# The node stage of a graph network in a longer software pipeline, with 172 features cut as 128 + 44

**Trace summary.** The page is one execution under the profiler, slowest core; times in us unless marked ns, Lnnn a source line. Parts: engine busy times, 40 slices in busy tenths (PEclk is TensorE's granted clock), DMA queues, the critical chain, the costliest instruction groups (busy, mean ns, idle before and its releaser), DMA issues.

```text
span 546.3 us, 15688 instructions
## 1 busy us (share of the span) xinstructions
PE 497.5 (91%) x5282; PEld 376.0 (69%) x5282; DVE 389.6 (71%) x1123; ACT 342.8 (63%) x636; POOL 125.0 (23%) x196
## 2 busy tenths in 40 slices
PE   0499999999999999999999999999589999999983
PEld 0387888887878787878787888888465555556541
DVE  4577787877777777787778777777666666766653
ACT  0276666666666666666666666666266877788752
POOL 5622020202020202020202000000034544455441
PEclk9999999999999999999999999999789999999997
DMA  3726322212131313130313133130000100010001
GB/s 100 224 53 181 114 76 68 76 51 93 36 100 33 104 32 111 32 112 32 112 32 112 32 97 109 32 97 0 2 1 14 32 20 21 19 39 21 19 20 38
DMA packets 41081, 34.10 MB, mean 62 GB/s; under 512 B 3647, under 2 KB 39291, under 8 KB 41059
## 3 DMA queue, kind: packets, MB, share of 16 engines
q1 hardware_dynamic: 40203, 33.56, 20.3%
q10 hardware_dynamic: 856, 0.27, 0.2%
HBM read 19.11 MB, written 14.71 MB: 62 GB/s over the span
## 4 chain that ended last, share of the span: by engine, by line
PE 70%; DVE 10%; ACT 6%; issue 5%; POOL 4%; DMA 3%; DVEq 1%; SPq 0%; POOLq 0%
PE ps L862 33%; PE ps L882 11%; PE ps L893 7%; PE ps L867 6%; PE ps L973 4%; PE ps L853 4%; PE ps L961 3%; POOL yrstd L576 3%; ACT o_sb L492 2%; DVE u L650 2%; ACT nrm L470 2%; DVE ybn L786 2%; ACT z L463 1%; DVE bn L743 1%; DVE y L780 1%
## 5 line engine op out<-in xcount | busy, mean ns | idle before, releaser
L862 PE MATMUL ps<-w2t,h 128*128 128x128 f32 x1664 | 213.2, 282 | 0.0
L862 PEld LDWEIGHTS ps<-w2t,h 128*128 128x128 f32 x1664 | 195.6, 193 | 1.2 <-issue 0.9
L653 DVE SCALAR_TENSOR_TENSOR h<-ps,relu 128x512 f32<-128x512 f32 x208 | 133.9, 685 | 72.7 <-ACT relu L414 72.7
L414 ACT ACTIVATE relu<-ps 128x512 f32<-128x512 f32 x208 | 112.9, 595 | 103.4 <-PE ps L867 103.4
L410 ACT ACTIVATE h<-ps 128x1024 f32<-128x1024 f32 x104 | 106.0, 1020 | 3.9 <-PE ps L853 3.9
L882 PE MATMUL ps<-h,onehot 128*32 128x129 f32 x1664 | 67.6, 279 | 7.3 <-DVE accT L687 7.3
L534 POOL TENSOR_TENSOR ea_part<-ea_sb,zero_pc 128x384 bf16<-128x384 f32 x13 | 13.0, 1002 | 234.3 <-DMA ea_sb<-in_ea 234.3
L882 PEld LDWEIGHTS ps<-h,onehot 128*32 128x32 f32 x1664 | 39.9, 109 | 34.7 <-issue 34.5
L853 PE MATMUL ps<-a,w 54*128 54x512 bf16 x208 | 39.9, 380 | 14.0 <-DMA a<-parts_dram 12.9
L650 DVE SCALAR_TENSOR_TENSOR u<-z 107x512 f32<-107x512 f32 (+3 forms) x52 | 35.3, 697 | 24.3 <-ACT z L463 22.9
L893 PE MATMUL ps<-oh,d_sb 128*128 128x96 f32 x208 | 48.3, 314 | 1.6 <-DVE accT L687 1.6
(11 more groups left out here) (80 smaller groups left out, 499.6 us busy)
## 6 DMA issues: line engine op xcount, KB each, us to landing
parts_dram<-ea_part SPq DMA_DIRECT2D x39, 288.0 KB, 3.0
a<-parts_dram SPq DMA_DIRECT2D x104, 108.0 KB
out<-o_sb SPq DMA_DIRECT2D x11, 256.0 KB, 2.3
ea_sb<-in_ea SPq DMA_DIRECT2D x13, 192.0 KB, 3.4
gdst<-in_dst_g SPq DMA_DIRECT2D x1, 416.0 KB
dst_sb<-in_dst_t SPq DMA_DIRECT2D x1, 416.0 KB, 5.3
wu<-in_wu1t SPq DMA_DIRECT2D x1, 214.0 KB
base_b<-base_dram SPq DMA_DIRECT2D x1, 208.0 KB, 3.3
```

The source lines that it names most:

```text
L414: act.activation(relu2[:, j % 2, g, :], ps[:, z2_bank(j, g), :], ACT.Relu, scale=1.0 - SLOPE)\
L653: return dve.scalar_tensor_tensor(out=out_, in0=z, scalar=SLOPE, in1=relu, op0=ALU.mult, op1=ALU.add)
L862: pe.matmul(ps[:, z2_bank(j, g), t * P:(t + 1) * P], h1[:, j % 2, g, t * P:(t + 1) * P], w2t[:, :], start=t == 0, stop=False, skip_group_c ...
```

**Starting point.**

| | before |
|---|---|
| median of 3 runs | 548.3 us (548.25 to 549.57) |
| the profiled execution's own time, and its span | 548.35 us, 546.3 us |
| TensorE matmuls busy | 497.5 us (91%) |
| VectorE busy | 389.6 us (71%) |
| ScalarE busy | 342.8 us (63%) |
| GpSimd busy | 125.0 us (23%) |
| mean granted TensorE clock, share of full | 0.984 |

**Task.**

```python
h = _leaky(edge_attr @ Wm1.T + bm1)
h = _leaky(h @ Wm2.T + bm2)
msg = h @ Wm3.T + bm3
aggr = jax.ops.segment_sum(msg, dst, num_segments=x.shape[0])
cat = jnp.concatenate([x, aggr], axis=-1)
...
nrm = (cat - mu) * jax.lax.rsqrt(var + 1e-05) * ln_g + ln_b
u = _leaky(nrm @ Wu1.T + bu1)
u = _leaky(u @ Wu2.T + bu2)
return u @ Wu3.T + bu3
...
x = _layernorm(x + _L0_gnn_ref(...))
```

**Patch.**

- A step is longer pipelined. In step s TensorE does super s's first layer, s-2's last layer, s+1's transposes, s-1's second layer and s+3's message product. The lists of the other engines follow; u1 is held twice.
- The 172 features are cut as 128 + 44. The 44 are padded with zeros to 64, and the two halves of the super's columns are stacked on partitions 0 to 63 and 64 to 127. The second layer's tail is thus two matmuls of 64 output rows by 256 columns per row block, and its bias and leaky work on 128x256 elements where they worked on 86x512. The last layer's tail takes 64 rows, from either half of the partitions, and the weights' tail is loaded twice.
- PSUM: the second layer's tail sits in the first half of bank 6, the last layer's output in the rest of bank 6 and the first half of bank 7.
- VectorE no longer does a part of super 1's normalisation; ScalarE does all of it, and takes each super's normalisation as the features x first and the messages in the next step.

```diff
-        wu2 = sb("wu2", [H1, 2, U2])
-        wu3 = sb("wu3", [H2, 2, D])
+        wu2 = sb("wu2", [H1, 2, P + HALF])
+        wu3 = sb("wu3", [P, 2, D])
         bu1c = sb("bu1c", [H1, 2])
-        bu2c = sb("bu2c", [H2, 2])
+        bu2c = sb("bu2c", [P, 2])
...
-        z1, u1 = (sb(n, [H1, 2, ST * P]) for n in ("z1", "u1"))
-        z2, u2 = (sb(n, [H2, 2, ST * P]) for n in ("z2", "u2"))
+        z1 = sb("z1", [H1, 2, ST * P])
+        u1 = sb("u1", [H1, 2, 2, ST * P])
+
+        z2a, u2a = (sb(n, [P, ST * P]) for n in ("z2a", "u2a"))
+        z2b, u2b = (sb(n, [P, ST * HALF]) for n in ("z2b", "u2b"))
...
-        def node_steps(step, first, last):
-            for s in range(first, last + 1):
-                step(s, s % 2, lambda q, s=s: 0 <= s + q < SUPERS)
+        def node_steps(step):
+
+            for s in range(-3, SUPERS + 3):
+                step(s, lambda q, s=s: 0 <= s + q < SUPERS)
 
         def tiles_of(n):
             return FIRST if n == 0 else ST
 
+        def tail_of(n):
+
+            return (HALF, P) if n == 0 else (P, 2 * P)
+
         def from_tile(n):
             return 0 if n == 0 else n * ST + (FIRST - ST)
+
+
+        layer3 = ps[:, 6:8, :].rearrange("p b n -> p (b n)")[:, 2 * P:6 * P]
...
+                sp.wait_ge(pads_zero, 3)
...
-                    (wu2[:, :, :], wu2t.rearrange("(a p) m -> p a m", p=H1)),
-                    (wu3[:, :, :], wu3t.rearrange("(a p) m -> p a m", p=H2)),
+                    (wu2[:, :, 0:U2], wu2t.rearrange("(a p) m -> p a m", p=H1)),
+                    (wu3[:, 0, :], wu3t[0:P, :]),
+                    (wu3[0:U2 - P, 1, :], wu3t[P:U2, :]),
+                    (wu3[HALF:HALF + U2 - P, 1, :], wu3t[P:U2, :]),
...
-            def add_bias(s, done, read, z, bank, bias, rows, ready):
+            def add_bias1(s):
                 n = tiles_of(s) * P
                 for h in range(2):
-                    act.wait_ge(done, 2 * s + h + 1)
+                    act.wait_ge(u1_done, 2 * s + h + 1)
                     if s >= 1:
-                        act.wait_ge(read, 2 * s + h - 1)
-                    act.activation(z[:, h, 0:n], ps[0:rows, bank + h, 0:n], ACT.Identity, bias=bias[:, h:h + 1])\
-                        .then_inc(ready, 1)
+                        act.wait_ge(u1_ready, 2 * s + h - 1)
+                    act.activation(z1[:, h, 0:n], ps[0:H1, 3 + h, 0:n], ACT.Identity, bias=bu1c[:, h:h + 1])\
+                        .then_inc(z1_ready, 1)
+
+            def add_bias2(s):
+                n = tiles_of(s) * P
+                rows, m = tail_of(s)
+                act.wait_ge(u2_done, 2 * s + 1)
+                if s >= 1:
+                    act.wait_ge(u2_ready, 2 * s - 1)
+                act.activation(z2a[:, 0:n], ps[:, 5, 0:n], ACT.Identity, bias=bu2c[:, 0:1]).then_inc(z2_ready, 1)
+                act.wait_ge(u2_done, 2 * s + 2)
+                if s >= 1:
+                    act.wait_ge(u2_ready, 2 * s)
+                act.activation(z2b[0:rows, 0:m], ps[0:rows, 6, 0:m], ACT.Identity, bias=bu2c[0:rows, 1:2])\
+                    .then_inc(z2_ready, 1)
...
-                    if n != 1:
-                        for t in range(nt):
-                            last = scaled(x_sb[:, t0 + t, :], t, 0)
-                        last.then_inc(nrm_ready, 1)
-                for t in range(nt // 2) if first else range(nt // 2, nt):
-                    last = scaled(msg[:, b, t, :], t, 1)
-                if not first:
-                    last.then_inc(nrm_ready, 1)
+                    for t in range(nt):
+                        last = scaled(x_sb[:, t0 + t, :], t, 0)
+                else:
+                    for t in range(nt):
+                        last = scaled(msg[:, b, t, :], t, 1)
+                last.then_inc(nrm_ready, 1)
...
-            def act_step(s, par, has):
-                if has(0):
-                    scale_nrmT(s)
-                if has(1):
-                    normalise(s + 1, True)
-                if has(0):
-                    add_bias(s, u1_done, u1_ready, z1, 3, bu1c, H1, z1_ready)
-                hurry = s == SUPERS - 1
-                if has(-1) and not hurry:
-                    finish(s - 1)
+            def act_step(s, has):
+                if has(-3):
+                    finish(s - 3)
                 if has(1):
                     normalise(s + 1, False)
                 if has(0):
-                    add_bias(s, u2_done, u2_ready, z2, 5, bu2c, H2, z2_ready)
-                if hurry:
-                    finish(s - 1)
-
-            node_steps(act_step, -2, SUPERS)
+                    add_bias1(s)
+                if has(2):
+                    normalise(s + 2, True)
+                if has(1):
+                    scale_nrmT(s + 1)
+                if has(-1):
+                    add_bias2(s - 1)
+
+            node_steps(act_step)
...
-            def pool_step(s, par, has):
-                if has(-1):
-                    scales(s - 1, ystats_ready, yrstd_step, out_ready, 1, ymv, yrstd, ymrs, yrstd_ready)
+            def pool_step(s, has):
                 if has(2):
                     scales(s + 2, stats_ready, rstd_step, nrm_ready, 2, mv, rstd, mrs, rstd_ready)
-                if has(0):
-                    add_bu3(s, par)
-
-            node_steps(pool_step, -2, SUPERS)
+                if has(-1):
+                    add_bu3(s - 1)
+                if has(-2):
+                    scales(s - 2, ystats_ready, yrstd_step, out_ready, 1, ymv, yrstd, ymrs, yrstd_ready)
+
+            node_steps(pool_step)
...
-            def mlp_leaky(s, z_ready, read, read_per, u, z, ready):
+            def leaky1(s):
                 n = tiles_of(s) * P
+                if s >= 2:
+                    dve.wait_ge(u2_done, 2 * (s - 1))
                 for h in range(2):
-                    if h == 0 and s >= 1:
-                        dve.wait_ge(read, read_per * s)
-                    dve.wait_ge(z_ready, 2 * s + h + 1)
-                    leaky(u[:, h, 0:n], z[:, h, 0:n]).then_inc(ready, 1)
+                    dve.wait_ge(z1_ready, 2 * s + h + 1)
+                    leaky(u1[:, s % 2, h, 0:n], z1[:, h, 0:n]).then_inc(u1_ready, 1)
+
+            def leaky2(s):
+                n = tiles_of(s) * P
+                rows, m = tail_of(s)
+                if s >= 1:
+                    dve.wait_ge(u3_done, s)
+                dve.wait_ge(z2_ready, 2 * s + 1)
+                leaky(u2a[:, 0:n], z2a[:, 0:n]).then_inc(u2_ready, 1)
+                dve.wait_ge(z2_ready, 2 * s + 2)
+                leaky(u2b[0:rows, 0:m], z2b[0:rows, 0:m]).then_inc(u2_ready, 1)
...
-                dve.tensor_tensor(y[:, b, 0:nt, :], ps[:, 7, 0:nt * P].rearrange("p (t f) -> p t f", f=D),
+                dve.tensor_tensor(y[:, b, 0:nt, :], layer3[:, 0:nt * P].rearrange("p (t f) -> p t f", f=D),
...
-            def normalise_first():
-                dve.wait_ge(rstd_ready, 2)
-                dve.wait_ge(t_done, 2)
-                for t in range(ST):
-                    last = dve.tensor_scalar(nrm[:, 1, t, 0:D], x_sb[:, from_tile(1) + t, :], rstd[:, 1, t:t + 1],
-                                             mrs[:, 1, t:t + 1], ALU.mult, ALU.add)
-                last.then_inc(nrm_ready, 1)
...
-            def dve_step(s, par, has):
-                if has(-1):
-                    residual(s - 1)
-                    dve.wait_ge(ybn_ready, s)
-                if has(2) and s != -2:
-                    x_stats(s + 2)
-                if has(-1):
-                    y_moments(s - 1)
-                if s == SUPERS:
-                    finish_second_half(1 - par)
-                if s == 0:
-                    normalise_first()
-                if has(0):
-                    mlp_leaky(s, z1_ready, u2_done, 2, u1, z1, u1_ready)
-                if s == -3:
-                    x_stats(0)
+            def dve_step(s, has):
                 if has(2):
                     messages(s + 2)
                     dve.wait_ge(bn_ready, s + 3)
                     moments(s + 2)
+                if has(3):
+                    x_stats(s + 3)
                 if has(0):
-                    mlp_leaky(s, z2_ready, u3_done, 1, u2, z2, u2_ready)
-
-            node_steps(dve_step, -3, SUPERS)
+                    leaky1(s)
+                if has(-2):
+                    residual(s - 2)
+                    dve.wait_ge(ybn_ready, s - 1)
+                    y_moments(s - 2)
+                if s - 2 == SUPERS - 1:
+                    finish_second_half(s % 2)
+                if has(-1):
+                    leaky2(s - 1)
+
+            node_steps(dve_step)
...
-            def mlp_layer(s, in_ready, read, bank, w, act_in, rows, done):
+            def layer_u1(s):
                 n = tiles_of(s) * P
                 if s >= 1:
-                    pe.wait_ge(read, 2 * s)
+                    pe.wait_ge(z1_ready, 2 * s)
                 for k in range(2):
```

(101 more changed lines are left out.)

**Effect.** Run time went down by 2.5%.

The changed kernel took 534.5 us (median of 4 runs, 533.42 to 535.41), the kernel before beside it 548.92 us: ratio 0.9745, interval 0.9725 to 0.9765. Medians and ratios in this document are of fast executions; of the ten with the new cut alone one was slow (561.1 us) and is left out.

What follows compares the result with a forecast made beforehand. The prediction took TensorE to bound the node stage: a step falling from 11.25 to about 9.75 us saves 16.5 us over 11 steps, less 3 us for fill and normalise, so 13.5 us off gives 535 us, range 528 to 544.

Steps and rivals of the forecast that it cites:

- TensorE sets the pace in the node stage: Node stage: TensorE bounds the 11.25 us step, busy 9.63 of 10 us, waiting only 0.37 us for VectorE's second-layer leaky output.
- price of 1.1 us a step for the cut: Node stage, TensorE: split matmuls save 0.7 us in the second layer and 0.4 us in the last layer.
- Side by side in halves: Second and last layers: matmuls in two array halves overlap, gaining a factor 1.7, taken from 3 for four edge-stage strips.
- the wait of 0.37: Node stage: the longer pipeline puts other work before each dependent layer, removing TensorE's 0.37 us wait per step.
- What the fill takes back: Two more pipeline stages to fill, and super 1's normalise returning from VectorE to ScalarE, cost 3 us.
- ScalarE's queue would become the loop: ScalarE's in-order queue over four supers sets the step, takes back 1.5 us; fill and drain cost 4 more: 552 us; slower 0.07.
- 8.7 us a step: Node stage: ScalarE's work per step, scaled from 7.32 per 10 us less half a bias, fitting into 9.75 us with little slack.

**Why the prediction was right, and where its reasons were not.**

**The main cause.** The step of a full super fell from 11.25 to 9.81 us, because the longer pipeline took the step out of a loop of waits through four engines and left TensorE's work as its only limit (0.82 us), and because the new cut makes that work 0.62 us shorter. What each does alone:

| | cut 86 + 86 | cut 128 + 44 |
|---|---|---|
| order of before | 548.7 to 548.9 us, step 11.25 | 547.3 us, step 10.82 |
| longer pipeline | 543.8 us, step 10.43 | 534.5 us, step 9.81 |

In the step the two nearly add up: 0.82 and 0.43 us alone, 1.44 together. In the total they do not: 4.9 and 1.4 us alone, 14.4 together, each against the run of the kernel before beside it. Twelve steps alone would have given 9.8 and 5.2 us; the rest was lost ahead of the steady part and behind it. In the profiled execution with the pipeline alone the first layer of super 1 starts 3.2 us later than before (2.8 with both parts), and 2.9 us more are lost behind it (1.1 with both). With the cut alone one early step took 12.98 us, and TensorE's clock fell at the end. How these losses come about was not tried.

**The total, 535 us forecast and 534.5 measured,** came out because the step was right: 9.75 us forecast, 9.81 measured. But the step was right partly by luck: two of its terms were wrong by almost the same amount in opposite directions.

**"TensorE sets the pace in the node stage" was the step of the argument that failed.** It was read from a busy share of 9.63 in 10 us and a wait of only 0.37 us a step. But the wait that the profile marks understates the slack. With nothing waiting, the same matmuls in the old cut take 10.43 us a step, so before, 0.82 us of the 11.25 were due to the loop: the marked 0.37, and slots that are longer beside a wait (the transposes 1.09 us against 0.87). The loop was a chain of waits from one last layer to the next, over VectorE's residual and statistics, GpSimd, ScalarE's scaling and bias and VectorE's leaky; TensorE's second layer was not in it. So with the new cut alone, in the old order, the step fell by 0.43 us, what the loop itself lost, and the total by 1.4 us. The forecast's price of 1.1 us a step for the cut would have given some 12 us.

**Side by side in halves: right.** The forecast took a factor of 1.7 for matmuls in two halves of the array, from one of 3 in four strips in the edge stage. With every tail matmul forced into one half of the array (a run that leaves half of the tail's features undone) the second layer's tail took 1.88 us against 1.02 in two halves, a factor of 1.8; the last layer's tail 1.08 against 0.65, a factor of 1.7. The page "TensorEngine Tiling (Array Packing)" of the Trainium skill, section "Theoretical Speedup", gives up to 2x for dimensions of 64 or less; these measurements agree. Without the overlap the change would have been a small loss: 550.5 us against 547.9 beside it. Its step of 11.11 us is longer than that of the equal cut in the same order (10.43 us): the second layer takes 0.25 us more, the last layer 0.28, and the transposes and the message product, which follow the tails, 0.16.

**The sizes of the terms.** The forecast gave the cut 0.7 us in the second layer and 0.4 in the last, 1.1 in all, and the pipeline the wait of 0.37. Measured with one part changed at a time, the cut gave 0.62 us on top of the pipeline (0.61 in the second layer and 0.16 in the last, less 0.16 by which the transposes and the message product got longer), and the pipeline 0.82 us alone. The cut was priced too high and the pipeline too low, and 1.47 met 1.44. For the last layer's tail the forecast was close (0.6 us, measured 0.65); its saving came out too large because 2.02 us, the row's busy time, was taken as the price before. From start to start that layer took 1.86 us.

**What the fill takes back: 3 us forecast,** off 16.5 us for 11 steps. There are 12 full supers; at 1.44 us 17.3 us were to be had, and the profiled span fell by 13.4 us (the median by 14.4). Of the 3.9 us lost, 2.8 lie ahead of super 1's first layer. There TensorE waits 3.13 us at the first super's first layer against 0.34 before, behind a scaling that ScalarE's new order puts after another super's normalisation; in the fill its granted clock was 0.57 of full, where it was 0.67. What another order would give back was not tried.

**The rival, that ScalarE's queue would become the loop,** did not happen: ScalarE was busy 8.5 to 9.0 us in each 10 us window, some 8.5 us a step, and the steady chain of waits held TensorE alone. The forecast of 8.7 us a step came close, but not by its own working: 7.32 us per 10 us scaled to a step of 11.25 us is 8.2, and less half a bias it is below 8.

**What to carry to other kernels.**

Before pricing a saving on the busiest engine, follow the chain of waits over one period of the loop. If the period goes through other engines, work that is saved outside the chain turns into waits, however busy the engine is: here the second layer got 0.56 us shorter, and the step fell only by the 0.43 us that the chain itself lost. A small marked wait is no proof of the contrary, since 0.37 us of it stood for a slack of 0.82. Breaking the loop with more work between producer and consumer and shortening the engine's work gave 14.4 us together, where alone they gave 4.9 and 1.4. The cut into one full block and a small tail paid here only because the tail's matmuls were spread over different halves of the array, which was worth 1.3 us of an 11.1 us step.

**What the runs showed of the hardware that was not expected.**

The order of issue did not matter for the overlap: with neighbouring tail matmuls mostly in the same half the two tails still took 1.02 and 0.65 us, as with alternating halves, while in one half they took 1.88 and 1.08. With four instructions of one half ahead of the four of the other they still start two at a time, 13 to 14 ns apart, where in one half alone they start 0.22 us apart; so matmuls of the second half must start ahead of some of the first half that stand before them in the program. The records do not say which half an instruction uses, and how the engine arranges this, no run shows. The page "TensorE: Matmul & The Clock Gate" of the Trainium skill, in "Part 3: Packing small matmuls — row/col tiling", says that matmuls start strictly in order; by that a matmul that finds its half busy would hold up those for the other half, and the order should have mattered. The measurement decides against that reading here.

In the profiled run of the new cut alone the last super's second-layer tail took 1.98 us instead of 1.08 us. The granted clock was 1.00 up to 532 us, 0.61 from 532 to 533 and 0.50, which is 1.2 GHz, from 533 to 537; ahead of the fall TensorE had waited 0.81 and 0.63 us before the two halves of that layer. In the changed kernel the clock was 1.00 up to 524 us, where its last matmuls ran. The waits alone don't decide it: the kernel before waited 0.81, 0.81 and 0.80 us in its drain and was granted 1.00 from 530 to 538 us. The same page of the Trainium skill, "Part 1: The HAM clock gate", says that the default is throttled and activity releases it; a fall after matmuls thinned out agrees with that, but the kernel before shows that such thinning can pass without one. This execution had the lowest mean clock of the nine that count (0.977, the others 0.981 to 0.987), so the fall probably does not come in each; no trace of another one shows it.
